# Layers two to four of a graph network: rows-on-partitions outputs, no copies of x and adjacency, a split Gram product and layer norm on ScalarE

**Profile.** How to read it: one execution, slowest core, us unless ns; L and a number is a source line. 1 busy time by engine, 2 the same in 40 slices (tenths; PEclk the granted TensorE clock), 3 DMA queues, 4 the chain that set the end, 5 groups by cost and what they waited for, 6 DMA issues and landing times.

```text
span 1501.7 us, 24651 instructions
## 1 busy us (share of the span) xinstructions
PE 1412.0 (94%) x8168; PEld 1086.0 (72%) x8168; DVE 1202.1 (80%) x2873; ACT 996.4 (66%) x1443; POOL 952.0 (63%) x747
## 2 busy tenths in 40 slices
PE   4999999999999999999979999999989888999995
PEld 3788888888888888888866666676656555677774
DVE  3888888888888888888845777777779998777776
ACT  1688888888888888888844444444444445477776
POOL 0778878878878878878755555556534443354544
PEclk8899999999999999999989999999989999999998
DMA  8100000000000000000000000000000000011112
GB/s 246 36 8 15 15 8 15 13 10 15 8 15 15 9 15 15 8 15 23 1 20 0 1 1 1 1 1 2 1 0 1 1 1 1 1 43 43 38 42 64
DMA packets 43583, 28.86 MB, mean 19 GB/s; under 512 B 3137, under 2 KB 39362, under 8 KB 43458
## 3 DMA queue, kind: packets, MB, share of 16 engines
q1 hardware_dynamic: 41442, 27.20, 6.3%
q10 hardware_dynamic: 2016, 0.08, 0.1%
HBM read 18.89 MB, written 8.39 MB: 18 GB/s over the span
## 4 chain that ended last, share of the span: by engine, by line
PE 65%; DVE 20%; issue 6%; POOL 5%; ACT 3%; DMA 1%; ACTq 0%; DVEq 0%; POOLq 0%
PE psum L617 10%; PE psum L929 7%; PE psum L603 5%; PE psum L1315 5%; PE psum L451 4%; PE psum L592 4%; PE psum L453 4%; PE psum L452 4%; PE psum L1316 4%; DVE softmax_words L743 3%; DVE softmax_words L776 3%; DVE x_all L436 2%; POOL norm_words L428 2%; PE psum L1308 2%; PE psum L1300 2%
## 5 line engine op out<-in xcount | busy, mean ns | idle before, releaser
L861 POOL TENSOR_TENSOR work<-work,softmax_words 128x1024 f32<-128x1024 f32 x128 | 242.9, 1898 | 137.9 <-DVE softmax_words L743 137.8
L617 PEld LDWEIGHTS psum<-work 128*128 128x128 f32 x2048 | 249.1, 192 | 12.0 <-ACT work L687 2.7
L617 PE MATMUL psum<-work 128*128 128x128 f32 x2048 | 250.3, 275 | 2.2 <-ACT work L687 2.2
L827 POOL TENSOR_TENSOR work<-work,softmax_words 128x1024 f32<-128x1024 f32 x128 | 243.2, 1900 | 4.3 <-DVE softmax_words L779 4.3
L743 DVE TENSOR_REDUCE softmax_words<-work 128x8 f32<-128x1024 f32 x128 | 155.9, 1218 | 66.3 <-ACT work L702 66.3
L428 POOL TENSOR_TENSOR norm_words<-norm_words,minus_half 128x4 f32<-128x4 f32 x64 | 65.0, 1015 | 196.2 <-DVE norm_words L415 196.2
L672 ACT ACTIVATE work<-psum 128x1024 f32<-128x1024 f32 x128 | 131.2, 1025 | 71.5 <-PE psum L617 71.4
L994 ACT ACTIVATE work<-work,rmsw 128x512 f32<-128x512 f32 x128 | 90.5, 724 | 119.7 <-DVE work L1031 119.5
L803 DVE TENSOR_TENSOR work<-psum,work 128x1024 f32<-128x1024 f32 x128 | 154.9, 1211 | 6.8 <-ACT work L695 4.9
L776 DVE TENSOR_REDUCE softmax_words<-work 128x8 f32<-128x1024 f32 x128 | 154.9, 1210 | 0.0
L656 ACT ACTIVATE work<-work 128x1024 f32<-128x1024 f32 x128 | 135.2, 1056 | 29.2 <-POOL work L861 27.0
(11 more groups left out here) (175 smaller groups left out, 3247.2 us busy)
## 6 DMA issues: line engine op xcount, KB each, us to landing
work<-in_adj SPq DMA_DIRECT2D x32, 256.0 KB, 2.7
out<-x_all SPq DMA_DIRECT2D x32, 256.0 KB, 2.3
work<-in_L_gnn_fc_w SPq DMA_DIRECT2D x1, 512.0 KB, 3.5
work<-in_L_gnn_fp_w SPq DMA_DIRECT2D x1, 512.0 KB, 6.1
x_all<-in_x SPq DMA_DIRECT2D x1, 512.0 KB, 7.4
work<-in_L_gnn_W SPq DMA_DIRECT2D x2, 256.0 KB, 3.1
work<-in_L_gnn_W SPq DMA_DIRECT2D x2, 128.0 KB, 3.0
eye_sb<-in_eye ACTq DMA_DIRECT2D x1, 64.0 KB, 3.9
```

The source lines that it names most:

```text
L617: mm = pe.matmul(out_ps[:, q, :], probs_t[r % 2][:, h, :], feat[:, r % 2, h, :], start=False, stop=(h == H - 1 and q == QUAD - 1))
L827: pool.tensor_tensor(score[:, r], score[:, r], recip[:, r % 2, :].unsqueeze(2).to_broadcast([P, H, P]), ALU.mult).then_inc(probs_made, 1)
L861: pool.tensor_tensor(score[:, r], score[:, r], neg_max[:, r % 2, :].unsqueeze(2).to_broadcast([P, H, P]), ALU.add).then_inc(shifted, 1)
```

**Starting point.**

| | before |
|---|---|
| time, median of 3 runs | 1502.88 us (1501.57 to 1504.33) |
| the profiled execution | 1503.5 us, span 1501.7 us |
| busy: PE, DVE, ACT, POOL | 1412.0, 1202.1, 996.4, 952.0 us |
| mean granted TensorE clock | 0.979 of full speed |

**Task.**

```python
def _L1_gnn_ref(x, adjacency, epsilon, W1, b1, rms_weight, W2, b2):
    agg = epsilon * x + jnp.einsum('bnm,bmd->bnd', adjacency, x)
    h = jnp.einsum('bnd,dh->bnh', agg, W1) + b1          # 512 hidden
    h = jax.nn.silu(_rmsnorm(h, rms_weight))
    return jnp.einsum('bnh,hd->bnd', h, W2) + b2

def _L2_gnn_ref(x, adj, eps, W1, b1, W2, b2):
    h = (1.0 + eps) * x + jnp.einsum('bnm,bmd->bnd', adj, x)
    return jax.nn.relu(h @ W1 + b1) @ W2 + b2            # 256 hidden

def _L3_gnn_ref(x, adj, W_t, b_t, W_h, theta):
    norm = jnp.power(jnp.sum(adj, axis=-1) + 1e-06, -0.5)[..., None]
    f_hom = jnp.einsum('bnd,de->bne', x, theta) * norm
    f_hom = jnp.einsum('bnm,bmd->bnd', adj, f_hom) * norm
    f_het = jnp.einsum('bnd,de->bne', x, W_h)
    gate = jax.nn.sigmoid(jnp.einsum('bnd,de->bne', x, W_t) + b_t)
    return jax.nn.elu(gate * f_hom + (1.0 - gate) * f_het)

x = _layernorm(x + _L0_gnn_ref(x, adj, ...))             # graph attention, 8 heads
x = _layernorm(x + _L1_gnn_ref(x, adj, ...))
x = _layernorm(x + _L2_gnn_ref(x, adj, ...))
x = _layernorm(x + _L3_gnn_ref(x, adj, ...))
```

**Modification.** In layers two and three the output product takes the hidden rows as its stationary side, one matmul for each graph and chunk, so that it comes out with nodes on the partitions; the transposes back are gone, and the bias, now along the free axis, is added by VectorE. The aggregate reads `x` itself, and layer four reads the adjacency itself: the copies are gone. The Gram product becomes three matmuls on rounded halves, of the same operands as the hidden product; the halves of the aggregate are made by ScalarE (high) and VectorE (low) instead of VectorE and GpSimd. In layers two and three the norm's small operations go to GpSimd (four for each group) and its application to ScalarE, as in layer one; layer four loses VectorE's two small operations to GpSimd. The gate's bias comes from two matmuls over all 128 partitions (rounded halves against ones) in place of four of one row. The slots of all three layers are ordered anew (in layer three, for one group in each slot: output, second hidden chunk, aggregate, first hidden chunk, each of another group), two output banks of PSUM alternate, and the interleaving of neighbouring layers changes with them. Layer one's work stays as it was.

```diff

```

More of the change, by code:

```diff
@@ L405, in norm_moments @@
     dve.wait_ge(norm["stats"], g + 1)
+    wait(dve, norm["var_made"], 2 * g)
     for q in range(QUAD):
@@ L636, in normalise @@
                 return
[L637 to L642, removed]
+            norm_apply(act, k, norm, y, g)
         def gate(it, c, offset):
@@ L909, in tensor, with aggregate @@
     def tensor(pe):
[L910 to L913, removed]
-            pe.wait_ge(agg_split, g + 1)
-            after_last(pe, g, (k.split_made, 1))
-            after_last(pe, g, (before["probs_copied"], k.graphs), (before["feat_copied"], k.graphs))
+        def aggregate(g):
+            p = g % 2
+            pe.wait_ge(before["norm"]["x_next"], g + 1)
+            pe.wait_ge(diag_added, g + 1)
+            if g == 0:
+                pe.wait_ge(before["masked"], k.graphs)
+            wait(pe, agg_copied, g)
+            wait(pe, agg_split, g)
+            for q in range(QUAD):
+                mm = pe.matmul(agg_ps[:, q * P:(q + 1) * P], k.x[:, g * QUAD + q, :], adj[:, p, q, :],
+                               start=True, stop=True)
+            mm.then_inc(agg_made, 1)
@@ new lines, in spread_root, with hidden @@
+        def spread_root(g):
+            pe.wait_ge(root_made, g + 1)
+            for q in range(QUAD):
+                mm = pe.transpose(root_ps[:, q * P:(q + 1) * P], root[:, q:q + 1].to_broadcast([P, P]), k.eye[:, :])
+            mm.then_inc(root_spread, 1)
+        def hidden(g, chunk):
+            p = g % 2
+            pe.wait_ge(agg_split, g + 1)
+            if g == 0 and chunk == 0:
+                pe.wait_ge(k.split_made, 1)
+                pe.wait_ge(before["probs_copied"], k.graphs)
+                pe.wait_ge(before["feat_copied"], k.graphs)
@@ new lines, in slot @@
+            g = place(t, 2, GROUPS)
+            if g is not None:
+                aggregate(g)
+            g = place(t, -1, GROUPS)
+            if g is not None:
+                output(g, 2)
+            g = place(t, 0, GROUPS)
+            if g is not None:
+                hidden(g, 2)
+            g = place(t, 1, GROUPS)
+            if g is not None:
+                squares(g)
+            g = place(t, -1, GROUPS)
+            if g is not None:
+                output(g, 3)
+            g = place(t, 0, GROUPS)
@@ new lines, in slot @@
+            if g is not None:
+                hidden(g, 3)
+            g = place(t, 0, GROUPS)
+            if g is not None:
+                output(g, 0)
+            g = place(t, 1, GROUPS)
+            if g is not None:
+                hidden(g, 0)
+            g = place(t, 1, GROUPS)
+            if g is not None:
+                spread_root(g)
+            g = place(t, 0, GROUPS)
+            if g is not None:
+                output(g, 1)
+            g = place(t, 1, GROUPS)
+            if g is not None:
+                hidden(g, 1)
@@ new lines, in degree_root, with deviation, slot @@
+        def degree_root(g):
+            if g == 0:
+                pool.wait_ge(before["degree_added"], 1)
+            pool.tensor_tensor(k.root[:, bass.ds(g * QUAD, QUAD)], k.degree[:, bass.ds(g * QUAD, QUAD)],
+                               k.minus_half[:, :], ALU.pow).then_inc(degree_rooted, 1)
+        def deviation(g):
+            norm_root(pool, k, norm, g)
+        def slot(t):
+            g = place(t, 1, GROUPS)
+            if g is not None:
+                take_root(g)
+            g = place(t, 3, GROUPS)
+            if g is not None:
+                diagonal(g)
+            g = place(t, -2, GROUPS)
+            if g is not None:
+                deviation(g)
+            g = place(t, 2, GROUPS)
+            if g is not None:
+                degree_root(g)
@@ new lines, in aggregate @@
+        def aggregate(g):
+            p = g % 2
+            pe.wait_ge(before["norm"]["x_next"], g + 1)
+            pe.wait_ge(diag_added, g + 1)
+            if g == 1:
+                pe.wait_ge(before["agg_copied"], GROUPS)
+                pe.wait_ge(before["agg_split"], GROUPS)
+            wait(pe, agg_split, g - 1)
+            for q in range(QUAD):
+                mm = pe.matmul(agg_ps[p][:, q * P:(q + 1) * P], k.x[:, g * QUAD + q, :], adj[:, p, q, :],
+                               start=True, stop=True)
+            mm.then_inc(agg_made, 1)
@@ new lines, in output @@
+        def output(g):
+            p = g % 2
+            if g == 0:
+                pe.wait_ge(before["hid_scaled"], k.hid1 * GROUPS)
+            wait(pe, norm["summed"], g - 1)
+            pe.wait_ge(hid_relu, HC * g + HC)
+            for chunk in range(HC):
+                for q in range(QUAD):
+                    mm = pe.matmul(out_ps[:, p, q, :], hid[:, p, chunk, q * P:(q + 1) * P], k.v2[:, chunk, :],
+                                   start=(chunk == 0 and q == 0), stop=(chunk == HC - 1 and q == QUAD - 1))
+            mm.then_inc(out_made, 1)
@@ new lines, in relu, with normalise, slot @@
+        def relu(g, chunk):
+            p = g % 2
+            act.wait_ge(hid_made, HC * g + chunk + 1)
+            if g == 0 and chunk == 0:
+                act.wait_ge(before["hid_made"], k.hid1 * GROUPS)
+            wait(act, out_made, g - 1)
+            act.activation(hid[:, p, chunk, :], hid_ps[:, chunk, :], ACT.Relu, bias=k.c1[:, chunk:chunk + 1])\
+               .then_inc(hid_relu, 1)
+        def normalise(g):
+            norm_apply(act, k, norm, y[:, g % 2], g)
+        def slot(t):
+            g = place(t, -2, GROUPS)
+            if g is not None:
+                normalise(g)
+            g = place(t, 1, GROUPS)
@@ new lines, in add_x, with moments, slot @@
+        def add_x(g):
+            p = g % 2
+            dve.wait_ge(bias_added, g + 1)
+            wait(dve, norm["x_next"], g - 1)
+            dve.tensor_tensor(y[:, p], out_ps[:, p], group_of(k.x, g), ALU.add).then_inc(norm["summed"], 1)
+        def moments(g):
+            norm_moments(dve, k, norm, y[:, g % 2], g)
+        def slot(t):
+            g = place(t, 2, GROUPS)
+            if g is not None:
+                low_agg(g)
+            g = place(t, 0, GROUPS)
+            if g is not None:
+                add_bias(g)
+            g = place(t, 0, GROUPS)
+            if g is not None:
+                add_x(g)
+            g = place(t, 0, GROUPS)
+            if g is not None:
+                moments(g)
@@ new lines, in turn, with features @@
+        def turn(g):
+            pe.wait_ge(before["norm"]["x_next"], g + 1)
+            if g == 0:
+                pe.wait_ge(layer1["norm"]["summed"], GROUPS)
+            wait(pe, x_t_copied, g)
+            for q in range(QUAD):
+                mm = pe.transpose(turn_ps[:, q, :], k.x[:, g * QUAD + q, :], k.eye[:, :])
+            mm.then_inc(x_turned, 1)
+        def features(g):
+            p = g % 2
+            pe.wait_ge(x_t_copied, g + 1)
+            if g == 0:
+                pe.wait_ge(k.gate_loaded, k.GATE_LOADED)
+            wait(pe, feat_scaled, g)
+            for q in range(QUAD):
+                mm = pe.matmul(feat_ps[:, q, :], x_t[:, p, q, :], k.theta[:, :], start=True, stop=True)
+            mm.then_inc(feat_made, 1)
@@ new lines, in pair @@
+        def pair(g):
+            p = g % 2
+            pe.wait_ge(x_t_copied, g + 1)
+            if g == 0:
+                pe.wait_ge(before["hid_relu"], k.hid2 * GROUPS)
+                pe.wait_ge(k.row_set, 1)
+            if g == 1:
+                pe.wait_ge(before["norm"]["summed"], GROUPS)
+            wait(pe, het_copied, g - 1)
+            wait(pe, gate_tanh, g - 1)
+            for half in range(2):
+                for q in range(2 * half, 2 * half + 2):
+                    pe.matmul(pair_ps[:, p, q], x_t[:, p, q, :], k.w_ht[:, :, :], start=(q == 2 * half), stop=False)
+                mm = pe.matmul(pair_ps[:, p, 2 * half:2 * half + 2, 1, :], rounded(k.ones_rows[:, :]),
+                               rounded(k.gate_pair[:, :].unsqueeze(1).to_broadcast([P, 2, P])), start=False, stop=True)
+            mm.then_inc(pair_made, 1)
@@ new lines, in hom, with slot @@
+        def hom(g):
+            p = g % 2
+            pe.wait_ge(feat_scaled, g + 1)
+            if g == 0:
+                pe.wait_ge(before["agg_split"], GROUPS)
+            wait(pe, differ, g - 1)
+            for q in range(QUAD):
+                mm = pe.matmul(hom_ps[p][:, q, :], k.adj_t[:, g * QUAD + q, :], feat[:, p, q, :], start=True, stop=True)
+            mm.then_inc(hom_made, 1)
+        def slot(t):
+            g = place(t, 2, GROUPS)
+            if g is not None:
+                hom(g)
+            g = place(t, 3, GROUPS)
+            if g is not None:
+                features(g)
+            g = place(t, 4, GROUPS)
+            if g is not None:
+                turn(g)
+            g = place(t, 3, GROUPS)
+            if g is not None:
+                pair(g)
@@ new lines, in exponential, with normalise, slot @@
+        def exponential(g):
+            p = g % 2
```

(63 more changed lines are left out.)

871 lines of the change are left out of this document (383 added, 488 removed).

**Forecast.** TensorE was taken to pace layer two, VectorE largely layer three, both to be close to layer four's pace. Savings of 13, 45 and 32 us sum to 90 us, giving 1413 us, range 1380 to 1450 us.

**After the run.** Faster: a run takes 8.2% less time than it did.

| | before | after |
|---|---|---|
| median of 4 runs | 1503.61 us (1501.57 to 1504.62) | 1380.37 us (1379.85 to 1381.84) |
| ratio of after to before | | 0.9184, 95% interval 0.9168 to 0.9199 |
| span of the profiled execution | 1501.7 us | 1377.8 us |

What follows compares the result with a forecast made beforehand.

Steps and rivals of the forecast that it cites:

- Layer four: Layer four: 6.3 us a group becomes 5.3 us with two short matmuls and no copies, bounded by VectorE; 32 us less.
- Layer three: Layer three: VectorE loses norm application and copy, TensorE then sets the pace; 6.1 to 4.7 us a group, 45 us less.
- the step that priced the norm's application: Layer three: VectorE loses the norm's application, 39.1 us busy, 1.9 us a group; ScalarE has room for it.
- Layer two: Layer two, paced by TensorE: without transposes back and with a split Gram product, 0.4 us less a group, 13 us in all.
- The passages: Between layers: starts and ends of layers stay about as they are, so nothing was counted for them.
- The rival: Rebuilt layers: new cross-engine chains don't fit shorter slots, TensorE stands 1 us in each of 96 groups; about 1515 us; slower 0.05.

**Why the prediction had the direction right and the size too small.**

The forecast was 1413 us, 90 us less; measured were 1380 us, 123 us less. Layers two, three and four were forecast at 13, 45 and 32 us and their passages at nothing; measured were 15, 42, 46 and some 20 us. So two terms were too small, and in layer three the starting value and the cause were misread. The forecast's range was 1380 to 1450 us: the median of 1380.37 us lies at its very edge, with two of the four executions below it, and that it lies inside is luck.

**The main cause** of the 123 us is that what set the pace in layers three and four went away. In layer four that was TensorE, held by the four one-row bias matmuls of each group: with them back alone, everything else as after, the kernel took 1425.85 us, which gives back 45 of the 123 us, and the layer 6.39 instead of 4.96 us a group. In layer three it was VectorE, and most of that was no work of its own: its first norm operation of each group stood still behind GpSimd's addition of the diagonal, 1.29 instead of 0.34 us. With that addition alone put later in the kernel before, layer three went from 5.39 to 4.43 us a group and the kernel to 1475.78 us, 26 us less. After the change the meeting doesn't occur. That is not only because ScalarE now applies the norm: with the application alone back on VectorE, none of its 256 operations in layers two and three takes 0.4 us, so the new order of the slots already keeps the two apart.

**Layer four: the term that was mis-sized.** The prediction took 6.3 us a group and, with VectorE as the next bound, 5.3 us after: 32 us. Measured were 6.41 and 4.96 us: 46 us. That TensorE and its one-row matmuls came first was right, and so was the next engine: with the bias left out of the kernel before, VectorE was busy 97% of the time. But a group then took 4.99 us, not 5.3 us. No working is shown for the 5.3 us, and a sum over VectorE's kinds of operation comes out too high: over 1330 to 1450 us of the kernel before they add up to 102 us, while VectorE was busy for 91.97 us, as neighbouring operations overlap. The copies of `x` and the adjacency, which the prediction counted with the rest, had next to no part in it: without the bias, and with the copies, the layer already ran at 4.99 us. The Trainium skill's page "TensorE: Matmul & The Clock Gate", section "Why this matters for your kernels", says of small contractions that one matmul over 32 rows takes as long as one over 128. This trace agrees for one row: a record of the one-row float32 matmul takes 321 ns for 128 columns, one over 128 rows 282 ns.

**Layer three: right in size by two errors that met, which is luck.** The prediction read 6.1 us a group, from a window that ran 20 us past the layer's last aggregate, and forecast 4.7; the median was 5.39, and it became 4.07 us, so 42 us where 45 were forecast. VectorE did set the pace before (busy 93% of 1130 to 1260 us). But the step that priced the norm's application at 1.9 us of VectorE's work failed: four such operations take 1.11 us. With the application back on VectorE alone, the kernel after took 1395.5 us and layer three 4.26 us a group, VectorE 96% busy; had its price been 2.07 us there too, some 5.2 us were expected. The other 0.96 us was the meeting with GpSimd. The Trainium skill's page "SBUF — State Buffer", section "Who interferes with whom", says that VectorE and GpSimd share a pair of ports under an exclusive lock, that `tensor_scalar` can take it, and that the one that comes second waits for the whole instruction. The trace agrees: in one group of the kernel before, GpSimd's addition starts at 1202.53 us and takes 1.27 us, VectorE's operation starts at 1202.60 us and takes 1.29 us, and it ends 0.08 us after the addition. Where the last 0.36 us went, from 4.43 to 4.07, was not run by itself; the four transposes back, which TensorE no longer makes (their records cover 0.60 us of a group), and the copy of `x`, which VectorE no longer makes (0.42 us), are candidates.

**Layer two: as forecast.** 13 us were forecast and 15 us measured (9.75 to 9.27 us a group), with TensorE busy throughout (200.00 of 200 us). The split Gram product gives 0.18 us of a group: with it undone alone the kernel took 1384.8 us. The rest, 0.30 us, is left to the transposes back, which no run put back; that part is argued, not shown.

**The passages: the step that failed outright.** The prediction took the starts and ends of layers to stay about as they are, and so left out 20 us. In the profiled execution of the kernel before, TensorE stood idle again and again at the passages from layer one to two and from two to three, for up to 1.5 and 2.5 us at a time, and its granted clock fell to the lower of its two levels, 1.2 GHz, for 10.2 us at each and 3.4 us more after the first; in the kernel after, it stays at 2.4 GHz from 758 to 1362 us. Put back at the passage from one to two alone, the old order of slots cost the new kernel 13 us: TensorE waited 5.8 us for half of the Gram matrix, and the granted clock was 0.51 from 776 to 790 us. The kernel before didn't make that half, so how its own loss at this passage divides between the old order and its other waits stays open. The passage from two to three wasn't tried.

The rival, that the longer chains across engines would not fit into the shorter slots and would make TensorE stand for 1 us in each of the 96 groups, did not come about: TensorE is busy throughout in layers two and three, and in layer four, which got shorter too, it stands for 12 of 120 us, 0.5 us a group. The time of 1515 us that was given for this rival doesn't follow from its terms: 96 us on top of 1413 us make 1509 us.

**What to carry to other kernels.**

Before pricing an operation by its mean, look at its instances one by one in order of time: a mean of 585 ns was three operations of 340 and one of 1290 that sat out another engine's instruction, and one wait was worth 26 us. A bias added by a one-row matmul cost TensorE here at least as much as a full matmul of the same columns (records of 321 and 282 ns); folding it into fewer, wider products gave 45 us. At the seams between stages, look at the granted clock and at what TensorE waits for first: placing the next layer's first slots earlier was worth 13 us in the new kernel, nearly as much as layer two's rebuilt inner loop (15 us).

**What the runs showed of the hardware that was not expected.**

GpSimd is held in the same way. In layer four after the change, its 128x4 multiplication takes 0.20 us in one group and 1.30 us in the next, the long one while VectorE runs two operations with both inputs in SBUF (1293.69 to 1294.98 us), the short one while VectorE reads PSUM (GpSimd, in order of time):

```profile
1293.74 1.30 POOL L420 TENSOR_TENSOR norm_words<-norm_words 128x4 f32<-128x4 f32 x1
...
1298.40 0.20 POOL L420 TENSOR_TENSOR norm_words<-norm_words 128x4 f32<-128x4 f32 x1
```

The chain of work that ended last runs through this multiplication every 9.9 us, the time of two groups, and through GpSimd's root and sum around it (the longest pieces of the chain, start and duration):

```profile
1289.79 1.66 POOL work L1587
1292.62 1.04 POOL norm_words L418
1293.74 1.31 POOL norm_words L420
1299.70 1.66 POOL work L1587
```

So the layer's last pace, 4.96 us a group, may be GpSimd's chain as much as VectorE at 93%. What the long multiplication costs the kernel was not measured.
